# Second attention: the mask added by VectorE, the maximum subtracted by GpSimd

**Trace summary.** The page is one execution under the profiler, slowest core; times in us unless marked ns, Lnnn a source line. Parts: engine busy times, 40 slices in busy tenths (PEclk is TensorE's granted clock), DMA queues, the critical chain, the costliest instruction groups (busy, mean ns, idle before and its releaser), DMA issues. The chain is left out here.

```text
span 1557.1 us, 40752 instructions
## 1 busy us (share of the span) xinstructions
PE 1388.8 (89%) x14512; PEld 1185.3 (76%) x14512; DVE 1057.3 (68%) x2399; ACT 964.9 (62%) x3423; POOL 512.8 (33%) x550
## 2 busy tenths in 40 slices
PE   3518999999959999999998999999999999956678
PEld 2417888888749999999997788888888888845545
DVE  5307888888647787777875566667766667645676
ACT  1107999999824454444544677777767777745554
POOL 8303444444422112122120222222222223129945
PEclk9759999999969999999999999999999999988875
DMA  7210000000000000000000000000000000000002
GB/s 231 80 43 27 30 27 27 27 27 27 1 14 15 8 13 13 7 13 7 13 7 1 2 2 1 0 0 0 0 0 0 0 0 0 0 1 0 0 24 72
DMA packets 17380, 29.69 MB, mean 19 GB/s; under 512 B 2737, under 2 KB 7919, under 8 KB 17330
## 3 DMA queue, kind: packets, MB, share of 16 engines
q1 hardware_dynamic: 15794, 26.50, 5.4%
q0 software_dynamic: 1536, 2.53, 0.6%
HBM read 24.07 MB, written 3.74 MB: 18 GB/s over the span
## 5 line engine op out<-in xcount | busy, mean ns | idle before, releaser
L1148 ACT ACTIVATE f_silu<-f_psD 128x228 f32<-128x228 f32 x256 | 92.2, 360 | 192.9 <-PE f_psD L275 191.5
L790 POOL TENSOR_TENSOR a_E<-a_E,a_rinv 114x912 f32<-114x912 f32 x64 | 109.3, 1709 | 283.9 <-DVE a_rinv L830 283.9
L816 DVE TENSOR_REDUCE a_rmax<-a_psS 114x8 f32<-114x912 f32 x128 | 141.7, 1107 | 78.6 <-PE a_psS L522 76.0
L717 ACT ACTIVATE a_E<-a_E,a_exp_scale 114x114 f32<-114x114 f32 x512 | 191.5, 382 | 0.5 <-DVE a_E L822 0.5
L850 DVE TENSOR_TENSOR a_qkT_low<-a_psM,a_qkT_high 128x456 f16<-128x456 f32 (+1 forms) x192 | 118.6, 625 | 62.8 <-ACT a_qkT_high L683 53.0
L1266 DVE TENSOR_TENSOR f_hid<-f_silu,f_psW 128x228 f32<-128x228 f32 x256 | 99.8, 390 | 82.9 <-ACT f_silu L1148 65.9
L790 POOL TENSOR_TENSOR f_x<-f_x,a_rinv 114x912 f32<-114x912 f32 x64 | 108.8, 1709 | 119.5 <-DVE a_rinv L830 119.5
L717 ACT ACTIVATE f_x<-f_x 114x114 f32<-114x114 f32 x512 | 144.0, 288 | 0.0
L273 PE MATMUL f_psU<-f_late_high,f_hid_high 128*114 128x256 bf16 x512 | 141.7, 277 | 1.1 <-DVE H L1286 0.8
L273 PE MATMUL a_psM<-a_xT_high,a_late_high 128*128 128x228 f16 x512 | 136.6, 267 | 3.7 <-DVE a_xT_low L850 3.7
L275 PE MATMUL f_psU<-f_late_high,f_hid_low 128*114 128x256 bf16 x512 | 139.6, 273 | 0.0
(11 more groups left out here) (261 smaller groups left out, 4307.5 us busy)
## 6 DMA issues: line engine op xcount, KB each, us to landing
a_next_piece<-f_late_dram SPq DMA_DIRECT2D x16, 256.0 KB, 2.6
a_after_piece<-a_late_dram SPq DMA_DIRECT2D x16, 256.0 KB, 2.8
f_next_piece<-a_late_dram SPq DMA_DIRECT2D x16, 256.0 KB, 2.6
f_x<-patches_dram SPq DMA_DIRECT2D x11, 333.0 KB, 6.1
out_dram<-H SPq DMA_DIRECT2D x32, 114.0 KB
H<-tok_rows SPq DMA_DIRECT2D x32, 37.0 KB
raw_f_gate<-f_gate_dram SPq DMA_DIRECT2D x1, 768.0 KB, 4.2
raw_f_up<-f_up_dram SPq DMA_DIRECT2D x1, 768.0 KB, 5.7
```

The costliest lines, as they stand in the source:

```text
L717: m = act.activation(E[d][0:S, n, :], E[d][0:S, n, :], ACT.Exp, scale=scale, accum_out=rsum[d][0:S, n:n + 1])
L790: pool.tensor_tensor(E[d][0:S], E[d][0:S], rinv[d][0:S, :].unsqueeze(2).to_broadcast([S, 8, S]), ALU.mult).then_inc(scaled, 1)
L816: dve.tensor_reduce(rmax[d % 2][0:S, :], psS[0:S, :, 0:S], AX.X, ALU.max).then_inc(max_done, 1)
L1148: act.activation(act_s[j % 2][:].rearrange("p s k -> p (s k)"), psD[j % 2][:, 0:PAIR], ACT.Silu).then_inc(silu_done, 1)
```

**Old kernel.**

| what | value |
|---|---|
| time, median of 3 runs | 1557.43 us (1557.28 to 1560.1) |
| the profiled execution's own time | 1559.22 us |
| its span in the profile | 1557.1 us |
| TensorE busy in the span | 1388.8 us (89%) |
| VectorE busy | 1057.3 us (68%) |
| ScalarE busy | 964.9 us (62%) |
| GpSimd busy | 512.8 us (33%) |
| mean granted TensorE clock | 0.936 of full speed |
| second attention, from the first to the last exponential | 867.1 to 1372.5 us |

**Reference program.**

```python
h = h + _L1_attn_ref(_layernorm(h, axis=-1), L1_attn_w_q, L1_attn_w_k, L1_attn_w_v, L1_attn_w_o)

def _L1_attn_ref(x_q, w_q, w_k, w_v, w_o):
    q = jnp.einsum('ntc,hdc->nhtd', x_q, w_q)
    k = jnp.einsum('ntc,hdc->nhtd', x_q, w_k)
    v = jnp.einsum('ntc,hdc->nhtd', x_q, w_v)
    a = jnp.einsum('nhtd,nhsd->nhts', q, k) / math.sqrt(q.shape[3])
    t = a.shape[2]
    causal_forbidden = jnp.arange(t)[:, None] < jnp.arange(t)[None, :]
    a = jnp.where(causal_forbidden[None, None], -jnp.inf, a)
    a = jax.nn.softmax(a, axis=3)
    y = jnp.einsum('nhts,nhsd->nthd', a, v).reshape(a.shape[0], t, -1)
    return y @ w_o
```

**Patch.** In the second attention the mask matmuls go. VectorE adds the mask as it moves the scores from PSUM to `E` (`mask_scores`), and takes the maximum from `E`; GpSimd subtracts it there. The next scores wait for the masked move. The orders of the second attention's slot are new on every engine, and `rmax` has four buffers. In all norms that use `Norm.rows`, the rows are normalised by `scalar_tensor_tensor`, with the second factor as a broadcast tensor, in place of `tensor_scalar`.

```diff
@@ -362,8 +362,8 @@
         for s in range(2):
-            dve.tensor_scalar(dst(s), rows_of(self.H, q, s), self.mv[0:S, s, 0:1], self.rstd[0:S, s:s + 1],
-                              ALU.subtract, ALU.mult).then_inc(ready, 1)
+            dve.scalar_tensor_tensor(dst(s), rows_of(self.H, q, s), self.mv[0:S, s, 0:1],
+                                     self.rstd[0:S, s:s + 1].to_broadcast([S, D]), ALU.subtract, ALU.mult).then_inc(ready, 1)
 
@@ -394,7 +394,7 @@
         E = [room[:, k * 8 * S:(k + 1) * 8 * S].rearrange("p (h k) -> p h k", h=8) for k in range(DUOS)]
-    rmax = [sb(name + f"rmax{k}", [P, 8], F32) for k in range(2)]
+    rmax = [sb(name + f"rmax{k}", [P, 8], F32) for k in range(2 if twin else DUOS)]
     rsum = [sb(name + f"rsum{k}", [P, 8], F32) for k in range(DUOS)]
@@ -409,6 +409,7 @@
     scores_done, max_done, sub_done, exp_done = (sem(name + n) for n in ("scores_done", "max_done", "sub_done", "exp_done"))
+    masked_done = None if twin else sem(name + "masked_done")
     inv_done, scaled, turned, pT_done = (sem(name + n) for n in ("inv_done", "scaled", "turned", "pT_done"))
@@ -426,8 +427,9 @@
     else:
-        ORDER = [("v", 0), ("v", 1), ("v", 2), ("oT", 1), ("v", 3), ("xT", 0), ("xT", 1), ("proj", 0), ("qk", 0), ("qk", 1), ("oT", 2),
-                 ("qk", 2), ("qk", 3), ("oT", 3), ("qk", 4), ("qk", 5), ("proj", 1), ("qk", 6), ("qk", 7), ("oT", 0)]
+        ORDER = [("v", 0), ("oT", 1), ("v", 1), ("v", 2), ("v", 3), ("xT", 0), ("proj", 0), ("xT", 1), ("oT", 2),
+                 ("qk", 0), ("qk", 1), ("qk", 2), ("oT", 3), ("qk", 3), ("qk", 4), ("qk", 5), ("qk", 6), ("proj", 1),
+                 ("qk", 7), ("oT", 0)]
         BACK = [("oT", 1), ("oT", 2), ("oT", 3), ("proj", 0), ("proj", 1)]
@@ -509,8 +511,8 @@
                 if not (p.first and d == 0):
-                    pe.wait_ge(sub_done, p.val(DUOS, d))
-                for e in range(2):
+                    pe.wait_ge(sub_done if twin else masked_done, p.val(DUOS, d))
+                for e in range(2 if twin else 0):
                     pe.matmul(psS[0:S, 4 * e:4 * e + 4, 0:S], identb[0:S, 0:S], mask[0:S], start=True, stop=False,
@@ -520,7 +522,8 @@
                             m = pe.matmul(psS[0:S, 4 * e + i, 0:S], a[row:row + ROW, tile, s], b[row:row + ROW, QT + tile, s],
-                                          start=False, stop=(i == 3 and n == len(passes) - 1), skip_group_check=True)
+                                          start=(n == 0 and not twin),
+                                          stop=(n == len(passes) - 1 and (i == 3 or not twin)), skip_group_check=True)
                 m.then_inc(scores_done, 1)
@@ -631,32 +634,32 @@
                 shared(p, "v", 0)
+                scores(p, 0)
+                shared(p, "oT", 1)
                 shared(p, "v", 1)
-                scores(p, 0)
+                turn(p, 2, back=True)
                 shared(p, "v", 2)
-                shared(p, "oT", 1)
                 shared(p, "v", 3)
                 scores(p, 1)
                 shared(p, "xT", 0)
-                turn(p, 2, back=True)
+                shared(p, "proj", 0)
                 shared(p, "xT", 1)
-                shared(p, "proj", 0)
+                shared(p, "oT", 2)
+                turn(p, 3, back=True)
+                scores(p, 2)
                 shared(p, "qk", 0)
                 shared(p, "qk", 1)
-                shared(p, "oT", 2)
-                turn(p, 3, back=True)
+                scores(p, 3)
                 shared(p, "qk", 2)
-                scores(p, 2)
+                turn(p, 0)
+                shared(p, "oT", 3)
                 shared(p, "qk", 3)
-                shared(p, "oT", 3)
                 shared(p, "qk", 4)
-                scores(p, 3)
                 shared(p, "qk", 5)
-                turn(p, 0)
+                shared(p, "qk", 6)
                 shared(p, "proj", 1)
+                shared(p, "qk", 7)
                 turn(p, 1)
-                shared(p, "qk", 6)
-                shared(p, "qk", 7)
                 shared(p, "oT", 0)
@@ -750,31 +753,31 @@
                 copy_out(p, "v", 0)
+                copy_out(p, "oT", 1)
                 copy_out(p, "v", 1)
+                pT_copy(p, 2, back=True)
                 copy_out(p, "v", 2)
-                copy_out(p, "oT", 1)
+                copy_out(p, "v", 3)
                 exps(p, 0)
-                copy_out(p, "v", 3)
                 copy_out(p, "xT", 0)
-                pT_copy(p, 2, back=True)
                 copy_out(p, "xT", 1)
+                exps(p, 1)
+                copy_out(p, "oT", 2)
+                pT_copy(p, 3, back=True)
                 copy_out(p, "qk", 0)
                 copy_out(p, "qk", 1)
-                copy_out(p, "oT", 2)
-                pT_copy(p, 3, back=True)
-                exps(p, 1)
                 copy_out(p, "qk", 2)
                 copy_out(p, "oT", 3)
+                pT_copy(p, 0)
                 copy_out(p, "qk", 3)
-                exps(p, 2)
-                pT_copy(p, 0)
                 copy_out(p, "qk", 4)
                 copy_out(p, "qk", 5)
+                copy_out(p, "qk", 6)
+                exps(p, 2)
+                copy_out(p, "qk", 7)
+                pT_copy(p, 1)
+                copy_out(p, "oT", 0)
                 exps(p, 3)
-                copy_out(p, "qk", 6)
-                copy_out(p, "qk", 7)
-                copy_out(p, "oT", 0)
-                pT_copy(p, 1)
 
@@ -790,16 +793,27 @@
 
+            def subtract(p, d):
+                if twin or ended(p):
+                    return
+                pool.wait_ge(max_done, p.val(DUOS, d + 1))
+                pool.tensor_tensor(E[d][0:S], E[d][0:S], rmax[d][0:S, :].unsqueeze(2).to_broadcast([S, 8, S]),
+                                   ALU.subtract).then_inc(sub_done, 1)
+
             norm.root(pool, Pair(0))
 
             def slot(p):
                 if not (p.last or ended(p)):
                     norm.root(pool, p.shift(1))
+                subtract(p, 0)
                 scale_rows(p, 3, back=True)
+                subtract(p, 1)
                 scale_rows(p, 0)
                 if late and not ended(p):
                     split.low(pool, p, late["split"])
+                subtract(p, 2)
                 scale_rows(p, 1)
+                subtract(p, 3)
                 if final and not p.first:
@@ -812,8 +826,19 @@
                     return
+                if twin:
+                    dve.wait_ge(scores_done, p.val(DUOS, d + 1))
+                    dve.tensor_reduce(rmax[d % 2][0:S, :], psS[0:S, :, 0:S], AX.X, ALU.max).then_inc(max_done, 1)
+                else:
+                    dve.wait_ge(masked_done, p.val(DUOS, d + 1))
+                    dve.tensor_reduce(rmax[d][0:S, :], E[d][0:S], AX.X, ALU.max).then_inc(max_done, 1)
+
+            def mask_scores(p, d):
+                if ended(p):
+                    return
                 dve.wait_ge(scores_done, p.val(DUOS, d + 1))
-                dve.tensor_reduce(rmax[d % 2][0:S, :], psS[0:S, :, 0:S], AX.X, ALU.max).then_inc(max_done, 1)
+                dve.tensor_tensor(E[d][0:S], psS[0:S, :, 0:S], mask[0:S, 0:1, :].to_broadcast([S, 8, S]),
+                                  ALU.add).then_inc(masked_done, 1)
 
@@ -935,31 +960,31 @@
             def slot64(p):
+                mask_scores(p, 0)
                 moments(p)
+                largest(p, 0)
+                aggregate(p)
+                low_half(p, "oT", 1)
                 inverse(p, 3, back=True)
-                aggregate(p)
-                largest(p, 0)
-                subtract(p, 0)
                 rows(p)
-                low_half(p, "oT", 1)
+                mask_scores(p, 1)
                 largest(p, 1)
+                residual(p, 0)
                 low_half(p, "xT", 0)
+                inverse(p, 0)
                 low_half(p, "xT", 1)
-                subtract(p, 1)
-                residual(p, 0)
+                mask_scores(p, 2)
+                largest(p, 2)
                 low_half(p, "oT", 2)
+                inverse(p, 1)
                 low_half(p, "qk", 0)
+                mask_scores(p, 3)
                 low_half(p, "qk", 1)
-                largest(p, 2)
-                inverse(p, 0)
-                subtract(p, 2)
                 low_half(p, "qk", 2)
+                low_half(p, "oT", 3)
                 low_half(p, "qk", 3)
-                low_half(p, "oT", 3)
-                inverse(p, 1)
+                low_half(p, "qk", 4)
                 largest(p, 3)
-                subtract(p, 3)
-                low_half(p, "qk", 4)
                 residual(p, 1)
@@ -968,9 +993,9 @@
                 low_half(p, "qk", 7)
+                inverse(p, 2)
                 low_half(p, "oT", 0)
                 final_rows(p)
-                inverse(p, 2)
 
```

**Estimate beforehand.** The prediction took TensorE's instruction stream to bound the second attention. From 1557.4 us it took 27 for the removed mask matmuls and added 3 for the last pair: 1533 us, range 1525 to 1549.

**After the run.** Run time went up by 3.5%.

The changed kernel takes 1612.71 us (median of 4 runs, 1612.25 to 1614.66); the kernel before took 1558.76 us beside it (1557.28 to 1560.15). The ratio is 1.0349, with a 95% interval of 1.0331 to 1.0367: 54 us slower.

A forecast was written before the change was run, and what follows sets the result against it.

The forecast's parts named there:

- the mask matmuls hold TensorE: Second attention: two mask matmuls before each group of scores hold TensorE 0.47 us, on the path that sets the end.
- The size, 24 to 30 us: Gain from removing the second attention's mask matmuls: 64 groups at 0.38 to 0.47 us each.
- a change-over of at most 0.09 us a group: Part of the 0.47 us before each group's first score matmul on TensorE that was taken to stay, at most 0.09 us.
- its middle of 27 us: The gain for the removed mask matmuls as used in the forecast's sum: 27 us, out of 24 to 30 us.
- may get cheaper, on an engine that is not the limit: Second attention's normalised rows on VectorE, 873 ns each on average, may get cheaper; no gain was sized.
- the sum: Whole kernel: 1557.4 us less 27 for the mask matmuls, plus 3 for the last pair, is 1533 us.
- stays under half busy: GpSimd in the second attention gains 6.8 us per pair on some 7.6 us in 32, yet stays under half busy.
- the new orders put other matmuls over the longer way from scores to exponentials: Middle of the second attention: one more GpSimd pass, 1.7 us, and a handover are covered by other matmuls.
- The 2 to 4 us charged to the last pair: Last pair of the second attention: little is left to cover the longer way to the exponentials, costing 2 to 4 us.
- The strongest way to a slower kernel: TensorE waits 2 us per pair at the first scores or elsewhere, giving 1565 us; slower by over 0.2%: chance 0.09.

**Why the prediction was wrong.**

The main cause of the 54 us: in the second attention, once for every pair of images (a slot), GpSimd's new subtraction starts at the moment when VectorE starts the two normalised rows of the next pair, and from the second pair of rows on a scaling pass follows it without a gap. The rows take 3.77 us instead of 0.88 us and begin 0.40 us before TensorE is ready for them, TensorE waits 3.43 us, and in most slots its clock then falls to 1.2 GHz. With GpSimd's subtraction held back until the rows were written, and nothing else altered, the kernel took 1548.5 us instead of 1612.7 us.

- That the mask matmuls hold TensorE, and that this lies on the path: right. The size, 24 to 30 us, was slightly high. With the two matmuls left out of the kernel before, 1559.1 us became 1536.3 us, a gain of 22.8 us. The forecast let a change-over of at most 0.09 us a group stay, and its middle of 27 us counted half of that; all of it stays. From the last matmul ahead to the first score 0.57 us passed before and 0.19 us pass now: 0.38 us a group, or 64 x 0.38 = 24 us by the trace.

- That the normalised rows "may get cheaper, on an engine that is not the limit": this step failed, and with it the sum, which had no wait of TensorE for them. They went from 873 to 1924 ns each. The 873 ns were read as the price of the old form. They were a mean, in every slot of the middle, of one row at some 0.4 us and one that had waited for the end of a GpSimd pass: the pair at 1091.66 us took 1.62 us with a pass running until 1092.81 us, while the first two pairs of that kernel took 0.73 us. TensorE did not wait then, because the rows began 2.68 us before it transposed them; the new orders left 0.40 us. And an engine that is busy two thirds of the time is the limit wherever the busy one waits for that very instruction.

- That GpSimd "stays under half busy", and so has room: true (15.26 of 36 us) and no answer. What counted was not its share but which VectorE instruction ran beside it. The normalised rows of the final norm met a pass as well, 1155 ns each on average in the run with GpSimd's first pass held back, against 405 ns before, and in the middle no wait of TensorE for them shows there.

- That in the middle the new orders put other matmuls over the longer way from scores to exponentials: mostly right, and not free. Without its mask matmuls the kernel before takes 31.17 us a slot. With the rows out of the collision, by a wait on GpSimd or by another order on VectorE, slots took 31.93 and 31.95 us, some 0.77 us more. Over 15 slots that is some 12 of the 23 us that the mask gives. In the run with another order, the exponentials waited 2.54 us for GpSimd and pushed the copies of the transposed rows behind them.

- The 2 to 4 us charged to the last pair, beside the mask's gain: about right where the rows do not collide. In the run with GpSimd's subtraction held back, the last exponential began 51.9 us after the last rows (1312.8 to 1364.7 us). In the kernel before without its mask matmuls it was 49.5 us (1300.0 to 1349.5 us). That is 2.4 us more, of which up to 0.8 us are the waits of a slot. With the rows moved ahead of the first maximum it was 56.6 us (1312.5 to 1369.1 us), with a mean clock of 0.76 from 1348 to 1372 us; why it is longer there stays open.

- The strongest way to a slower kernel was told as waits of TensorE of 2 us in every pair, giving 1565 us, at the first scores or elsewhere. The kind was right. The place was another, the wait was 3.43 us, and what it does to the clock was left out of the sum altogether.

The sum with the measured terms: the mask gives back 15 x 1.54 = 23 us. TensorE's 15 waits for the rows take 48 us by the trace, 13 of them 3.42 or 3.43 us each. The slots beyond the 34.57 us of those with a full clock add up to about 25 us over the 13 from the second pair of rows to the last (474.2 us less 13 x 34.57). After the wait of the last pair the clock is at half from 1374 to 1380 us too, some 3 us more by my estimate. That makes 53 us, against 54 measured. The clock's part is borne out by the run with only the old form of the rows put back: 41.5 us of waits for 48.0, slots that exceed its 34.11 us at full clock by 4.5 us in all instead of 25, and 1582.7 us, 30 us less than the changed kernel. Of these 30 us, 6.5 us are the shorter waits; most of the rest is the clock.

The Trainium skill, page "SBUF — State Buffer", section "Who interferes with whom", says that VectorE and GpSimd share one pair of SBUF ports, which goes to whichever starts first for its whole instruction while the other blocks. It counts among VectorE's claimants instructions with two SBUF inputs and `tensor_scalar` in its two-port modes. The traces agree for both forms of the rows: 3.77 and 3.51 us beside two passes of 1.71 us and more, 0.88 and 0.73 us without them; in which mode the old form ran, no row says. The same section of the Trainium skill says that VectorE's reductions never contend on this chip, and that instructions with at most one SBUF input, outside those modes, do not. This agrees too: in the run with the rows ahead of the first maximum, the mask begun at 1154.52 us (its scores come from PSUM) and the maximum begun at 1155.65 us (out of SBUF) ran beside GpSimd passes, at 1.10 us each, as long as anywhere. That it is the ports which hold the rows up, no run here shows by itself; the runs show the coincidence and what removing it gives.

**What to carry to other kernels.**

Before work is moved to an idle engine, look up which instructions of the others will run at the same moment, and whether one of them waits for the same semaphore or the same result; here one wait on GpSimd, or two lines moved in VectorE's list, was worth 60 us. A mean that is twice the shortest duration of the same instruction and shape may hold a wait, as the 873 ns did here, and is to be taken apart before it is used as a price. When orders change, ask too how long before its reader an instruction will now begin: here 0.40 us in place of 2.68 us. When the bounding engine has no idle time, price a new wait by its length and by the clock after it.

**What was not expected of the hardware.**

- VectorE's instruction form hardly mattered to the collision: with one tensor input and two per-row numbers the pair took 3.51 us beside the two GpSimd passes, with two tensors 3.77 us. Away from them the form with two tensors was slower, 481 ns against 409 ns in the first attention.
- The second of the two rows did not get in between the two GpSimd passes: the second pass started within 0.04 us of the first's end (1187.33 us after 1185.66 + 1.71) and took 1.89 us in place of 1.71 us. What decides the order there stays open.
- A difference of 0.47 us in a wait that comes once a slot went with how often TensorE's clock fell: after 12 of 13 waits of 3.4 us in the changed kernel, and after 2 of 13 waits of 2.96 us with the old form of the rows. Over 288 us of the middle the mean clock was 0.92 and 1.00. What decides whether it falls at a given wait stays open. The half clock lasted on through several microseconds in which TensorE was fully busy.
